# Mamba: the scan's input made token-major and transposed, the states summed by transposes

### Which function is being tuned?

```python
xc, res = split(x @ W_in.T)
u = silu(conv(xc) + b_conv)                      # 4 taps along the tokens, per channel
dt, B, C = split(u @ W_xproj.T)                  # 16, 16, 16
delta = softplus(dt @ W_dt.T + b_dt)
dA = exp(einsum('bld,dn->lbdn', delta, -exp(A_log)))
dBu = einsum('bld,bln,bdl->lbdn', delta, B, u)
def step(h, inp):
    dA_t, dBu_t, c_t = inp
    h = dA_t * h + dBu_t
    return (h, einsum('bdn,bn->bd', h, c_t))
ys = scan(step, 0, (dA, dBu, C))
y = (ys + u * D) * silu(res)
return y @ W_out.T
```

### What does the change do?

The units of a sequence now run over the four channel tiles within each state. e is turned token-major once per sequence (eT), and for each state it is multiplied by B as a scale per partition (three token tiles on ScalarE, the fourth on GpSimd). TensorE transposes the product back, four 128x128 pieces a unit, into PSUM, where the scan reads it; dA now goes to SBUF. The product with C stays on GpSimd, with rings of 6 and 4. Its sum over the states is made by four accumulating transposes a unit into one of four PSUM banks, token-major; the skip term u * D is added there by matmuls with a diagonal matrix. VectorE gates the sum against silu(z), which is now token-major too; the gated result is transposed back for the output projection, which is evacuated to SBUF by ScalarE before its norm. The squares of the softplus move from GpSimd to VectorE. The split of B and C into three bfloat16 parts and the selectors are dropped. x, xr, u, z and e lose a buffer or more, and the side work is placed at other unit numbers.

The diff, cut to its core:

```diff
-    PAIR = 2
-    HALF = PAIR * NS
-    NU = CT // PAIR * HALF
-    RB, RC = 4, 8
+    NU = CT * NS
+    N = NB * NU
+    RS, RA, RH, RO, RC = 3, 6, 6, 6, 4
+    LAG = 4
+    ON_ACT = NT - 1
...
-        pS = [sc.ps(f"pS{k}", [P, L]) for k in range(PAIR)]
-        pD = [sc.ps(f"pD{k}", [P, L]) for k in range(2)]
+        pY = [sc.ps(f"pY{k}", [P, L]) for k in range(CT)]
         pB = [sc.ps(f"pB{k}", [P, L]) for k in range(2)]
         pX = [sc.ps(f"pX{k}", [P, L]) for k in range(2)]
...
 VectorE:
-                def state_in(n):
-                    a, u = n // NU, n % NU
-                    if u < PAIR or HALF <= u < HALF + PAIR:
-                        dve.wait_ge(z["e_ready"], CT * a + tile_of(u) + 1)
-                    if u % PAIR == 0:
-                        dve.wait_ge(z["b_ps"], n // PAIR + 1)
-                    if n >= RB:
-                        dve.wait_ge(z["scan_ready"], n - RB + 1)
-                    nc.vector.tensor_tensor(dB[:, n % RB, :], e_t[:, a % 2, tile_of(u), :], pB[n // PAIR % 2][:, :], ALU.mult)\
-                        .then_inc(z["db_ready"], 1)
...
+                def square(b):
+                    link(nc.vector.scalar_tensor_tensor(every(decay), every(decay), -2.0, every(decay), ALU.add, ALU.mult))
...
+                def scan(n):
+                    dve.wait_ge(z["da_ready"], n + 1)
+                    dve.wait_ge(z["b_ps"], n + 1)
+                    if n >= RH:
+                        dve.wait_ge(z["hc_ready"], n - RH + 1)
+                    nc.vector.tensor_tensor_scan(h_t[:, n % RH, :], dA[:, n % RA, :], pB[n % 2][:, :], 0.0,
+                                                 ALU.mult, ALU.add).then_inc(z["scan_ready"], 1)
+
+                def gate(o, ct):
+                    dve.wait_ge(z["sum_ps"], NU * (o + 1) - CT + ct + 1)
+                    dve.wait_ge(z["z_ready"], o + 1)
+                    part = res[:, o % 2, :, ct * P:(ct + 1) * P]
+                    nc.vector.tensor_tensor(part, part, pY[ct].rearrange("p (t d) -> p t d", t=NT), ALU.mult)\
+                        .then_inc(z["gated"], 1)
...
 ScalarE:
+                def et_in(b, t):
...
+                    nc.scalar.activation(eT[:, b % 2, t, :], bank(i)[:, :], ACT.Copy).then_inc(x_free[i % 2], 1)
+
+                def times_b(r, t):
+                    b, s = r // NS, r % NS
...
+                    if r >= RS:
+                        act.wait_ge(z["b_ps"], CT * (r - RS + 1))
+                    nc.scalar.activation(dBT[:, r % RS, t, :], eT[:, b % 2, t, :], ACT.Copy, scale=b_t[:, b % 2, t, s:s + 1])\
+                        .then_inc(z["dbt_act"], 1)
+
                 def decayed(n):
...
+                    if n >= RA:
+                        act.wait_ge(z["scan_ready"], n - RA + 1)
+                    nc.scalar.activation(dA[:, n % RA, :], delta[:, a % 2, ct, :], ACT.Exp, scale=a_neg[:, ct, s:s + 1])\
                         .then_inc(z["da_ready"], 1)
...
 TensorE:
+                def turn_e(b, t):
...
+                    for ct in range(CT):
+                        last = nc.tensor.transpose(out[:, ct * P:(ct + 1) * P], decay[:, ct, tok(t)], c.ident[:, :])
...
+                def input_of(n):
+                    r, ct = n // CT, n % CT
+                    if ct == 0:
+                        pe.wait_ge(z["dbt_act"], ON_ACT * (r + 1))
+                        pe.wait_ge(z["dbt_pool"], r + 1)
+                    if n >= 2:
+                        pe.wait_ge(z["scan_ready"], n - 1)
+                    for t in range(NT):
+                        last = nc.tensor.transpose(pB[n % 2][:, tok(t)], dBT[:, r % RS, t, ct * P:(ct + 1) * P], c.ident[:, :])
+                    last.then_inc(z["b_ps"], 1)
 
                 def add_state(n):
...
-                    nc.tensor.matmul(pS[i][:, :], c.ident[:, :], hC[:, n % RB, :], start=(s == 0), stop=(s == NS - 1))\
-                        .then_inc(z["sum_ps"], 1)
...
+                    for t in range(NT):
+                        last = nc.tensor.matmul(pY[ct][:, tok(t)], hC[:, n % RO, tok(t)], c.ident[:, :], is_transpose=True,
+                                                start=(s == 0 and t == 0), stop=(s == NS - 1), skip_group_check=True)
+                    last.then_inc(z["sum_ps"], 1)
+
+                def skip(a, ct):
...
+                    for t in range(NT):
+                        nc.tensor.matmul(pY[ct][:, tok(t)], u_t[:, a % 2, ct, tok(t)], d_diag[:, ct, :],
+                                         start=False, stop=False, skip_group_check=True)
...
+                for n in SLOTS:
+                    if n + 1 < N:
+                        input_of(n + 1)
+                    if LAG <= n < N + LAG:
+                        add_state(n - LAG)
...
 GpSimd:
+                def step_times(b, ct):
...
+                    nc.gpsimd.tensor_tensor(decay[:, ct, :], delta[:, b % 2, ct, :], u_t[:, b % 2, ct, :], ALU.mult)\
                         .then_inc(z["e_ready"], 1)
 
+                def times_b(r):
...
+                    nc.gpsimd.tensor_scalar(dBT[:, r % RS, t, :], eT[:, b % 2, t, :], b_t[:, b % 2, t, s:s + 1], 1.0, ALU.mult,
+                                            ALU.mult)\
+                        .then_inc(z["dbt_pool"], 1)
...
+                for n in SLOTS:
+                    if n < N:
+                        state_out(n)
+                    if n % CT == 1 and n < N and n % NU < NU - 2 * CT:
+                        times_b(n // CT + 2)
+                    if n % NU >= NU - 2 and n // NU + 1 < NB:
+                        times_b(NS * (n // NU + 1) + n % NU - (NU - 2))
```

More of the change, by code:

```diff
@@ L2531, in use_out @@
[L2531 to L2541, removed]
+        tok = lambda t: slice(t * P, (t + 1) * P)
+        order = [("turn", 0, k) for k in range(KD)] + [("conv", 0, ct) for ct in range(CT)] + [("xp", 0, 0)]
+        order += [("dt", 0, ct) for ct in range(CT)] + [("bc", 0, 0)] + [("et", 0, t) for t in range(NT)]
+        order += [("gate", 0, t) for t in range(NT)]
@@ new lines, in stage_mamba @@
+        for a in range(NB + 1):
+            b, o = a + 1, a - 1
+            if b < NB:
+                order += [("turn", b, k) for k in range(KD)] + [("conv", b, ct) for ct in range(CT)]
+            if o >= 0:
+                order += [("back", o, ct) for ct in range(CT)]
+            if b < NB:
+                order += [("xp", b, 0)] + [("dt", b, ct) for ct in range(CT)] + [("bc", b, 0)]
+            if o >= 0:
+                order += [("out", o, half) for half in range(2)]
+            if b < NB:
+                order += [("gate", b, 0), ("gate", b, 1)] + [("et", b, t) for t in range(NT)]
+                order += [("gate", b, 2), ("gate", b, 3)]
@@ L2543, in consumed, with use, bank @@
+        place = {key: i for i, key in enumerate(order)}
+        def use(what, b, i=0):
+            return place[(what, b, i)]
         def consumed(eng, i):
             eng.wait_ge(x_free[i % 2], i // 2 + 1)
[L2546 to L2561, removed]
+        def bank(i):
+            return pX[i % 2]
@@ L2563, in stage_mamba, with ahead, behind @@
+        def ahead(n, at):
+            b = (n - at) // NU + 1
+            return b if (n - at) % NU == 0 and 1 <= b < NB else 0
+        def behind(n, at):
+            o = (n - at) // NU - 1
+            return o + 1 if (n - at) % NU == 0 and 0 <= o < NB else 0
+        SLOTS = range(N + NU)
         with nc.Block() as block:
@@ L2594, in _, with store_y @@
+                def store_y(o):
+                    sp.wait_ge(z["y_out"], o + 1)
+                    sp.dma_start(rows(dst)[o], yn[:, :, :]).then_inc(z["y_st"], 16)
+                load_x(1)
                 store_c(0)
                 for a in range(NB):
[L2596 to L2607, removed]
+                    for s in range(NS):
+                        load_c(NS * a + s)
+                        if s == 1 and a >= 2:
+                            store_y(a - 2)
+                        elif s == 2 and a + 2 < NB:
+                            load_x(a + 2)
+                        elif s == 4 and a:
+                            load_xr(a - 1)
+                        elif s == 12 and a + 1 < NB:
@@ L2608, in _ @@
                             store_c(a + 1)
[L2609 to L2612, removed]
+                store_y(NB - 2)
+                load_xr(NB - 1)
+                store_y(NB - 1)
+                sp.wait_ge(z["y_st"], 16 * NB)
             @block.vector
@@ L2656, in upper, with conv @@
[L2656 to L2665, removed]
+                def conv(b, ct):
+                    i = use("conv", b, ct)
+                    dve.wait_ge(z["tap0"], CT * b + ct + 1)
+                    for j in range(CONV - 2, -1, -1):
+                        late = CONV - 1 - j
+                        last = nc.vector.scalar_tensor_tensor(u_t[:, b % 2, ct, late:], bank(i)[:, 0:L - late],
+                                                              w_conv[:, ct, j:j + 1], u_t[:, b % 2, ct, late:],
```

(108 more changed lines are left out.)

664 lines of the change are left out of this document (301 added, 363 removed).

### What did one profiled run look like?

One profiled execution on the slowest core, in us unless ns is written; L12 is line 12 of the kernel. 1 busy time (PEld: TensorE's weight loads), 2 busy tenths in 40 slices (PEclk: granted clock), 3 DMA queues, 4 the chain that ended last, 5 costly groups with the idle time before them and its releaser, 6 DMA issues. The chain is left out here.

```text
span 5489.3 us, 58661 instructions
## 1 busy us (share of the span) xinstructions
PE 4198.2 (76%) x20046; PEld 2536.7 (46%) x20078; DVE 2847.2 (52%) x4977; ACT 1766.9 (32%) x3177; POOL 2047.4 (37%) x2022
## 2 busy tenths in 40 slices
PE   5697787769999619827888697777777877599994
PEld 2575475436666419813444354222222322455662
DVE  5422552344444482235656222788899988521224
ACT  3212412323333202225555222444444434111222
POOL 3423043212222216531221111577767678340113
PEclk9767888889999859958999899878788878699997
DMA  4621241110000239853434201122122212250113
GB/s 116 216 84 43 76 158 42 48 47 8 16 8 8 95 112 296 252 159 95 117 99 111 69 25 42 58 63 66 59 59 62 69 59 69 93 194 23 46 46 139
DMA packets 325323, 473.14 MB, mean 86 GB/s; under 512 B 70998, under 2 KB 220822, under 8 KB 320902
## 3 DMA queue, kind: packets, MB, share of 16 engines
q1 hardware_dynamic: 309334, 439.06, 26.1%
q0 software_dynamic: 15696, 30.33, 2.0%
HBM read 343.65 MB, written 125.63 MB: 85 GB/s over the span
## 5 line engine op out<-in xcount | busy, mean ns | idle before, releaser
L2977 PE MATMUL mamba_pS<-mamba_hC,ident 128*128 128x512 f32 x1024 | 666.3, 748 | 297.0 <-POOL mamba_hC L3064 295.8
L3064 POOL TENSOR_TENSOR mamba_hC<-mamba_h_t,mamba_cb 128x512 f32<-128x512 f32 x512 | 665.6, 1303 | 356.3 <-DVE mamba_h_t L2688 342.3
L2688 DVE TENSOR_TENSOR_SCAN mamba_h_t<-mamba_pD,mamba_dB 128x512 f32<-128x512 f32 x512 | 623.4, 1218 | 63.6 <-ACT mamba_pD L2845 60.1
L2977 PEld LDWEIGHTS mamba_pS<-mamba_hC,ident 128*128 128x128 f32 x1024 | 205.2, 226 | 647.9 <-POOL mamba_hC L3064 569.4
L2845 ACT ACTIVATE mamba_pD<-mamba_delta,mamba_a_neg 128x512 f32<-128x512 f32 x512 | 345.6, 688 | 404.2 <-DVE mamba_h_t L2688 404.0
L2680 DVE TENSOR_TENSOR mamba_dB<-mamba_e_t,mamba_pB 128x512 f32<-128x512 f32 x512 | 341.2, 666 | 12.3 <-PE mamba_pB L2968 9.4
L2044 DVE TENSOR_REDUCE mha_nmax<-mha_pM 128x1 f32<-128x384 f32 (+3 forms) x352 | 217.1, 638 | 220.2 <-PE mha_pM L2326 217.8
L1677 POOL TENSOR_SCALAR mqa_prob<-mqa_prob,mqa_rinv 128x128 f32<-128x128 f32 (+3 forms) x256 | 136.9, 535 | 487.9 <-DVE mqa_rinv L1474 487.2
L1468 DVE TENSOR_REDUCE mqa_nmax<-mqa_pS 128x1 f32<-128x128 f32 (+3 forms) x256 | 124.7, 487 | 318.7 <-PE mqa_pS L1615 315.9
L1535 ACT ACTIVATE mqa_prob<-mqa_pS,mqa_nmax 128x128 f32<-128x128 f32 (+3 forms) x256 | 134.4, 525 | 462.0 <-DVE mqa_nmax L1468 462.0
L2163 ACT ACTIVATE mha_prob<-mha_pW 128x512 f32<-128x512 f32 (+1 forms) x352 | 190.6, 561 | 233.1 <-PE mha_pW L2344 231.3
(11 more groups left out here) (560 smaller groups left out, 9205.0 us busy)
## 6 DMA issues: line engine op xcount, KB each, us to landing
mamba_cb<-mamba_c SPq DMA_DIRECT2D x256, 256.0 KB, 3.1
expert_w<-in_L_ffn_W SPq DMA_DIRECT2D x48, 1024.0 KB, 5.8
delta_shared<-delta_w SPq DMA_DIRECT2D x64, 576.0 KB, 4.5
mha_qkT<-mha_parts_d SPq DMA_DIRECT2D x96, 256.0 KB, 6.6
delta_w<-delta_wst SPq DMA_DIRECT2D x32, 576.0 KB, 2.8
expert_w<-in_L_ffn_W SPq DMA_DIRECT2D x48, 256.0 KB, 6.3
top_w<-in_L_ffn_w SPq DMA_DIRECT2D x24, 512.0 KB, 11.5
top_xg<-top_slots SPq DMA_DIRECT2D x71, 128.5 KB, 2.0
```

The costliest lines, as they stand in the source:

```text
L2688: nc.vector.tensor_tensor_scan(h_t[:, n % RB, :], pD[n % 2][:, :], dB[:, n % RB, :], 0.0, ALU.mult, ALU.add).then_inc(z["scan_ready"], 1)
L2977: nc.tensor.matmul(pS[i][:, :], c.ident[:, :], hC[:, n % RB, :], start=(s == 0), stop=(s == NS - 1))\
L3064: nc.gpsimd.tensor_tensor(hC[:, n % RB, :], h_t[:, n % RB, :], cb[:, r % RC, :], ALU.mult)\
```

### What were the times without the change?

| | us |
|---|---|
| median of three runs (lowest, highest) | 5551.68 (5536.39, 5578.4) |
| span of the profiled execution | 5489.3 |
| busy in it: TensorE / VectorE / ScalarE / GpSimd | 4198.2 / 2847.2 / 1766.9 / 2047.4 |
| first and last scan of the Mamba stage start at | 3477.0, 4708.0 |
| busy between 3939 and 4093: TensorE / VectorE / ScalarE / GpSimd | 116.07 / 138.93 / 70.41 / 108.94 |

### What was expected?

VectorE was taken to bound the old kernel; after the change, four nearly level engines at about 130 us a sequence. Gain 24 us times 8 is 192, less about 15 at the ends: 5552 - 177 = 5375 us, range 5280 to 5500.

### Faster or slower?

The kernel now needs 3.9% less time.

The changed kernel takes 5333.56 us in the median of four runs (5323.54 to 5349.12), the kernel before 5547.18 us, also of four. The ratio is 0.9607, 95% interval 0.9574 to 0.9639: 214 us, 3.9% faster.

A forecast was written before the change was run, and what follows sets the result against it.

The forecast's parts named there:

- VectorE is the bound: Mamba stage: VectorE, busy 138.9 of about 154 us a sequence, limits the old kernel; dropping dB (42.0 us) leaves about 97.
- The new loads: Mamba, busy time a sequence after the change: ScalarE 109 us, GpSimd 102 to 115, TensorE about 117, VectorE about 97.
- All four nearly level: Mamba engines: similar loads, in-order TensorE and two PSUM buffers before the scan make a sequence about 130 us, not 117.
- the reserve for coupling: Mamba: the 13 us a sequence allowed above TensorE's 117 us, for nearly level engines and two PSUM buffers before the scan.
- 15 us lost at the ends: Mamba stage's ends: the longer way into the first scan and out of the last costs about 15 us.
- The way to the other side: Mamba, TensorE: transposes without overlap, 273 ns each, make 180 us a sequence, kernel near 5760 us; chance of slower 0.12.

### Why was the prediction right in its size, and where its steps were off?

The main cause of the gain is that VectorE, which was busy 143.1 us of the 158.2 of a whole sequence, has 42.1 us less to do, because it no longer multiplies e by B for each of the 512 units; its waits grew by 16.8 us and took part of this back, so the sequence is 25.3 us shorter. By the pace of the scans over the whole stage it is 27.6 us, 154.2 to 126.6. With one product of the same size put back on VectorE in the changed kernel, the kernel took 5496 us in place of 5334, and the pace was 143.3 us, so 16.7 of the 27.6 us are lost again. But the relief doesn't act alone: with the product cut to 8 columns in the old kernel only 8.8 us are gained, the other new parts with the product kept give 10.9, and the remaining 7.9 come only with both. The kernel took 5334 us where 5375 were predicted, in the range of 5280 to 5500.

*VectorE is the bound, and taking 42 us of products off it brings the gain.* Half right, and the weakest step. VectorE's busy time fell by 42 us as forecast; the squares and the gating that came to it (2.3 and 2.6 us) were not in the sum, nor were the split of B and C and the skip sums that left (6.8 and 2.9). But the product is not enough by itself: with it cut to 8 columns in the old kernel and nothing else changed, a sequence took 145.4 us, and VectorE stood idle 40 us of it. Each engine works in order, so the work for the next sequence that stands between the units held up the scans: projections on TensorE and their copies on ScalarE, the softplus, and GpSimd's squares, for which two neighbouring scans once started 10.2 us apart. Moving the squares off GpSimd, beside the small product, brought the old kernel to 140.8 us. The last 14 us down to 126.6 no run isolates. In whole sequences of the two traces VectorE is busy 110.0 us of 146.7 and 101.0 of 132.9, so 9 us of them are more relief of VectorE and 5 are fewer waits. By the diff, the projections now run in halves spread over more units, TensorE adds a state four units behind the scan in place of at once, the rings of h and of its product with C have six buffers in place of four, and the sums and e x B run as transposes; which of these spares the waits stays open. The deeper ring of dA is not needed: cut from six buffers to two, the changed kernel's sequence took 127.1 us.

*The new loads: ScalarE 109, GpSimd 102 to 115, TensorE 117, VectorE 97 us.* Measured in a whole sequence of 132.9 us: 97.5, 109.4, 105.6 and 101.0. GpSimd was met, and VectorE nearly; ScalarE and TensorE were put some 11 us too high, because both overlap one instruction with the next, and sums of records count the overlap twice. ScalarE's records add up to 109 us, the forecast's figure. The timeline after shows the overlap (start us, us):

```profile
3872.51 0.60 PE L3030 MATMUL mamba_pB<-ident,mamba_dBT 128*128 128x128 f32 x4
...
3872.95 0.60 PE L3039 MATMUL mamba_pY<-ident,mamba_hC 128*128 128x128 f32 x4
...
3885.28 0.71 ACT L2833 ACTIVATE mamba_dBT<-mamba_eT,mamba_b_t 128x512 f32<-128x512 f32 x1
...
3885.90 0.71 ACT L2842 ACTIVATE mamba_dA<-mamba_delta,mamba_a_neg 128x512 f32<-128x512 f32 x1
```

Scaled copy and exponential start 0.62 us apart while each record lasts 0.71; the forecast added 0.69 for each of them. On TensorE the two groups of transposes add up to 83 us (forecast 77) and the rest to 47 (forecast 40), so its terms were too low by 13 us. But a set of four that lasts 0.60 us starts 0.44 us behind the set before it, so each set overlaps its neighbours, a projection or another set, and the engine's busy time counts that once, which takes 24 us off the sum.

*All four nearly level, so not the longest engine's time but about 130 us.* This is the step that made the number good, in part by luck. The longest engine was to be TensorE with 117 us and is GpSimd with 109.4 in a whole sequence of 132.9, so the reserve for coupling, 13 us in the forecast, is in truth 23. Two errors met here and nearly cancelled: too long an engine and too little coupling. That the waits are spread was right: VectorE's idle time before the scans is ended by ScalarE (93 us in all), TensorE (86) and GpSimd (31). Of three parts tried on the changed kernel GpSimd counts most: 24 us less of its product with C took 8.0 us off a sequence, 9 us less on TensorE took 0.3 (one run each), and two buffers for dA in place of six added 0.5. The reason that the forecast gave for the reserve, two PSUM buffers between the transposes and the scan, no run changed.

*15 us lost at the ends.* Measured: 14.2 us into the first scan and 6.3 behind the last, 20.5.

*The way to the other side, each transpose at its full 273 ns, 180 us of TensorE a sequence.* It did not come: the records last 283 to 291 ns, but back to back they start 0.11 us apart, and the 514 recorded in a whole sequence kept TensorE busy 83 us, where the forecast had 77 for 512.

### What carries over to other kernels?

A product of two operands that limits one engine can be moved to others as a scaled copy, if a transpose brings it back; price the transposes by their spacing, not by their length. Before counting on an engine's relief, look at what the other engines do between the units and in which order: here the relief alone gave 9 of 28 us, and all of it only came when the other work was rearranged too. Where VectorE and GpSimd work at once, keep one input of a two-input VectorE instruction in PSUM, as the scan shows here.

### What did the runs show of the hardware that was not expected?

A scan over 128x512 float32 took 1.22 us with one input in PSUM, and 1.75 us in the mean (1.21 to 2.37) with both in SBUF while GpSimd ran products; GpSimd's product rose from 1.30 to 1.85 us in the mean with it.

TensorE's granted clock fell when its own work was cut. One is 2.4 GHz and 0.5 is 1.2 GHz, and a stretch's figure is the mean of the two: 0.82 in a sequence of the old kernel, 0.95 in the changed one, where over 500 of the 631 records were transposes; from there 0.86 when a quarter of the records were left out, and in the old kernel with the small product 0.71 in place of 0.85 when most sums were cut by half. So lightening TensorE gave back less than was taken away: the quarter of the records left out took 9 us off its busy time, where 27 were expected. The Trainium skill's page "TensorE: Matmul & The Clock Gate", section "Part 4: PE-mode transpose", says that the full clock doesn't engage for transposes. Here the granted clock was 0.95 with most of the work in transposes, and the measurement decides.
